# Query projection of an attention kernel: two tiles under one weight load, with the first normalization a step further ahead

## The edit

From tile 8 on (the ninth), the queries of tiles t and t+1, t even, are made together: each weight block is loaded once and 256 columns pass under it, of two neighbouring slots of the turned input. The turned input `n1T` therefore has four slots in place of two, and the sums lie in two neighbouring PSUM banks, `ps_q` and the bank that was spare. In steps with an even k TensorE makes the queries of k+2 and k+3, in odd ones none. To have tile k+3 ready, the load, the first statistics, the first normalization and the turning of `n1` run one step earlier for all tiles. VectorE still takes one tile of queries per step, with the same number of elements. The order of the other stages is the same.

```diff
-        n1T = sb("n1T", [P, 2, 2, C, P], F16)
+        n1T = sb("n1T", [P, 4, 2, C, P], F16)
...
-        ps_q = ps("ps_q", [P, D])
+        ps_pair = ps("ps_pair", [P, 2, D])
...
-        ps_spare = ps("ps_spare", [P, D])
+        ps_q, ps_spare = ps_pair[:, 0], ps_pair[:, 1]
...
+        PAIRED = TPB
...
+        def queries_of(b, t):
+
+            if at(b, t) < PAIRED:
+                return ps_q.rearrange("p (c n) -> p c n", n=P)
+            return ps_pair[:].rearrange("p h (j m n) -> p (h j) m n", m=2, n=P)[:, :, t % 2]
...
             def turn_n1(b, t):
 
                 due(sp, (n1_lo, at(b, t) + 1),
-                    (q_made, at(b, t) - 1), alone=True)
-                sp.dma_start_transpose(n1T[:, t % 2].rearrange("p a c n -> p (a c) n"),
+                    (q_made, at(b, t) - 3), alone=True)
+                sp.dma_start_transpose(n1T[:, t % 4].rearrange("p a c n -> p (a c) n"),
...
-            step = staged((-8, load), (7, store), (3, turn_o), (-4, turn_n1), (5, turn_n2), (0, turn_p))
+            step = staged((-9, load), (7, store), (3, turn_o), (-5, turn_n1), (5, turn_n2), (0, turn_p))
...
-            step = staged((6, n2_rest), (-1, q_rest), (-4, n1_rest), (5, deviation2), (-2, add_bo), (6, add_bias),
-                          (-7, deviation1))
+            step = staged((6, n2_rest), (-1, q_rest), (-5, n1_rest), (5, deviation2), (-2, add_bo), (6, add_bias),
+                          (-8, deviation1))
...
-            step = staged((-5, first_norm), (-2, place_keys), (0, exponentials), (0, p_high), (-5, n1_high), (5, second_norm),
+            step = staged((-6, first_norm), (-2, place_keys), (0, exponentials), (0, p_high), (-6, n1_high), (5, second_norm),
...
-                         in0=ps_q[:].rearrange("p (c n) -> p c n", n=P), scalar=factors[:, QUERY:QUERY + 1],
+                         in0=queries_of(b, t), scalar=factors[:, QUERY:QUERY + 1],
...
-            step = staged((-7, stat1), (7, result), (0, maximum), (0, shift), (2, reciprocals), (-2, take_q),
-                          (2, take_o), (3, o_rest), (4, residual), (-2, next_keys), (-7, moments1), (0, p_rest), (4, stat2),
+            step = staged((-8, stat1), (7, result), (0, maximum), (0, shift), (2, reciprocals), (-2, take_q),
+                          (2, take_o), (3, o_rest), (4, residual), (-2, next_keys), (-8, moments1), (0, p_rest), (4, stat2),
                           (4, moments2))
...
+            def queries_paired(b, t):
+
+                if t % 2 == 1 and at(b, t) > PAIRED:
+                    return
+                if at(b, t) < PAIRED:
+                    queries(b, t)
+                    return
+                if at(b, t) == PAIRED:
+                    pe.wait_ge(peak_taken, len(SHARED))
+                for turn in range(2):
+                    due(pe, (n1_turned[turn], rounds(b, t) * 16 + 16))
+                due(pe, (q_kept, at(b, t)))
+                for j in range(C):
+                    to = ps_pair[:, j // 2, 2 * P * (j % 2):2 * P * (j % 2) + 2 * P].rearrange("p (m n) -> p m n", n=P)
+                    for c in range(C):
+                        for i, (left, right) in enumerate(PASSES):
+                            last = pe.matmul(to, WqT[:, left, c, P * j:P * j + P], n1T[:, t % 4:t % 4 + 2, right, c],
+                                             start=(c == 0 and i == 0), stop=(c == C - 1 and i == 2))
+                last.then_inc(q_made, 2)
...
-            step = staged((-2, queries), (2, values), (4, project), (-1, scores), (6, forward))
+            step = staged((-2, queries_paired), (2, values), (4, project), (-1, scores), (6, forward))
```

More of the change, by code:

```diff
@@ L169, in xattn_ffn_kernel @@
         n2T = sb("n2T", [P, 2, 2, C, P], F16)
-        ps_q = ps("ps_q", [P, D])
+        ps_pair = ps("ps_pair", [P, 2, D])
         ps_proj = ps("ps_proj", [P, D])
         ps_ffn = ps("ps_ffn", [P, D])
-        ps_spare = ps("ps_spare", [P, D])
+        ps_q, ps_spare = ps_pair[:, 0], ps_pair[:, 1]
         ps_s = ps("ps_s", [P, 2, D])
         ps_o = ps("ps_o", [P, PAIRS, P])
-        banks = [ps_q[:], ps_proj[:], ps_ffn[:], ps_spare[:], ps_s[:, 0, :], ps_s[:, 1, :],
+        banks = [ps_q, ps_proj[:], ps_ffn[:], ps_spare, ps_s[:, 0, :], ps_s[:, 1, :],
                  ps_o[:, 0:4, :].rearrange("p a b -> p (a b)"), ps_o[:, 4:8, :].rearrange("p a b -> p (a b)")]
@@ L268, in shared_peaks @@
             return ps_spare[:, P * (col % 4):P * (col % 4) + P]
+        def queries_of(b, t):
+            if at(b, t) < PAIRED:
+                return ps_q.rearrange("p (c n) -> p c n", n=P)
+            return ps_pair[:].rearrange("p h (j m n) -> p (h j) m n", m=2, n=P)[:, :, t % 2]
         def proj_bank(b, t):
-            return ps_spare if isinstance(b, int) and at(b, t) > T - 4 and (T - t) % 2 else ps_proj
+            return ps_spare if isinstance(b, int) and at(b, t) > T - 4 and (T - t) % 2 else ps_proj[:]
         def ffn_bank(b, t):
-            return ps_q if isinstance(b, int) and at(b, t) > T - 6 and (T - t) % 2 else ps_ffn
+            return ps_q if isinstance(b, int) and at(b, t) > T - 6 and (T - t) % 2 else ps_ffn[:]
         block = stack.enter_context(nc.Block())
@@ L400, in _ @@
             turn_p(0, 2)
+            turn_n1(0, 7)
             for k in range(3, TPB):
@@ L554, in _ @@
             deviation1(0, 9)
+            n1_rest(0, 8)
+            deviation1(0, 11)
             for t in range(6):
@@ L745, in _ @@
             q_high(0, 4)
+            first_norm(0, 8)
+            n1_high(0, 8)
             for n in range(C):
@@ L893, in result @@
                 due(dve, (x2b_made, at(b, t) + 1))
-                dve.scalar_tensor_tensor(out=row, in0=ffn_bank(b, t)[:], scalar=factors[:, FFN:FFN + 1], in1=row,
+                dve.scalar_tensor_tensor(out=row, in0=ffn_bank(b, t), scalar=factors[:, FFN:FFN + 1], in1=row,
                                          op0=ALU.mult, op1=ALU.add).then_inc(y_made, 1)
@@ L958, in residual @@
                 due(dve, (xb_made, at(b, t) + 1))
-                dve.scalar_tensor_tensor(out=row, in0=proj_bank(b, t)[:], scalar=factors[:, PROJ:PROJ + 1], in1=row,
+                dve.scalar_tensor_tensor(out=row, in0=proj_bank(b, t), scalar=factors[:, PROJ:PROJ + 1], in1=row,
                                          op0=ALU.mult, op1=ALU.add).then_inc(x2_made, 1)
@@ L1059, in _ @@
             p_rest(0, 2)
-            statistics(9)
+            statistics(9, 10)
             for n in range(C):
@@ L1201, in queries @@
                         for i, (left, right) in enumerate(PASSES):
-                            last = pe.matmul(ps_q[:, P * j:P * j + P], WqT[:, left, c, P * j:P * j + P], n1T[:, t % 2, right, c],
+                            last = pe.matmul(ps_q[:, P * j:P * j + P], WqT[:, left, c, P * j:P * j + P], n1T[:, t % 4, right, c],
                                              start=(c == 0 and i == 0), stop=(c == C - 1 and i == 2))
                 last.then_inc(q_made, 1)
+            def queries_paired(b, t):
[16 more added lines that the diff above has]
+                last.then_inc(q_made, 2)
             def values(b, t):
@@ L1227, in project @@
                     for i, (left, right) in enumerate(PASSES):
-                        last = pe.matmul(proj_bank(b, t)[:], oT[:, t % 2, left, c], WoT[:, right, c],
+                        last = pe.matmul(proj_bank(b, t), oT[:, t % 2, left, c], WoT[:, right, c],
                                          start=(c == 0 and i == 0), stop=(c == C - 1 and i == 2))
@@ L1238, in forward @@
                     for i, (left, right) in enumerate(PASSES):
-                        last = pe.matmul(ffn_bank(b, t)[:], n2T[:, t % 2, left, c], ffn[:, right, c],
+                        last = pe.matmul(ffn_bank(b, t), n2T[:, t % 2, left, c], ffn[:, right, c],
                                          start=(c == 0 and i == 0), stop=(c == C - 1 and i == 2))
                 last.then_inc(ffn_made, 1)
-            step = staged((-2, queries), (2, values), (4, project), (-1, scores), (6, forward))
+            step = staged((-2, queries_paired), (2, values), (4, project), (-1, scores), (6, forward))
             for c in range(2):
```

## The program it belongs to

```python
def xattn(query, key, value, ...):          # query: layernorm(x), key and value: ctx
    q = query @ Wq.T + bq; k = key @ Wk.T + bk; v = value @ Wv.T + bv
    # 16 heads of 32
    scores = einsum('bqhd,bkhd->bhqk', q, k) / sqrt(32)
    out = einsum('bhqk,bkhd->bqhd', softmax(scores), v)
    return out.reshape(B, -1, 512) @ Wo.T + bo
x = x + xattn(layernorm(x), ctx, ctx, ...)
x = x + real(ifft(fft(layernorm(x)) @ w)) + bias
```

## The kernel as it stood

| What | Before |
|---|---|
| time, median of 3 runs | 700.53 us (700.08 to 700.57) |
| profiled execution: own time | 699.1 us |
| profiled execution: span | 697.2 us |
| TensorE matmul busy | 660.5 us (95%) |
| TensorE weight loads busy | 436.1 us (63%) |
| VectorE busy | 617.1 us (89%) |
| ScalarE busy | 409.4 us (59%) |
| GpSimd busy | 569.6 us (82%) |
| query matmuls, 3072 | 183.3 us busy |
| mean granted clock of TensorE | 0.99 |

### Its profile

How to read it: one execution, slowest core, us unless ns; L and a number is a source line. 1 busy time by engine, 2 the same in 40 slices (tenths; PEclk the granted TensorE clock), 3 DMA queues, 4 the chain that set the end, 5 groups by cost and what they waited for, 6 DMA issues and landing times.

```text
span 697.2 us, 19583 instructions
## 1 busy us (share of the span) xinstructions
PE 660.5 (95%) x7820; PEld 436.1 (63%) x7820; DVE 617.1 (89%) x926; ACT 409.4 (59%) x560; POOL 569.6 (82%) x660
## 2 busy tenths in 40 slices
PE   7895897999999999999999999999999999999996
PEld 3564674666666666666666666666666666666442
DVE  2976799999999999999999999989998999898964
ACT  2546557655666665676665676556766566754531
POOL 4396547989989998998999998998898999986652
PEclk9997999999999999999999999999999999999999
DMA  8963267899999999999999999999999999988884
GB/s 288 330 149 83 31 135 149 131 197 214 190 200 198 200 195 196 185 207 181 182 187 208 201 201 195 201 185 187 197 196 168 194 202 190 183 164 159 161 154 135
DMA packets 349502, 127.45 MB, mean 183 GB/s; under 512 B 337634, under 2 KB 337762, under 8 KB 349156
## 3 DMA queue, kind: packets, MB, share of 16 engines
q1 hardware_dynamic: 349412, 126.21, 94.9%
HBM read 25.51 MB, written 16.78 MB: 61 GB/s over the span
## 4 chain that ended last, share of the span: by engine, by line
PE 53%; DMA 12%; DVE 11%; POOL 8%; SPq 8%; issue 5%; ACT 2%; DVEq 0%; ACTq 0%; POOLq 0%
PE ps_ffn L1239 14%; PE ps_q L1202 14%; PE ps_proj L1228 14%; DMA oT<-o_parts 6%; PE ps_s L1189 4%; PE ps_o L1216 4%; DMA rows<-in_x_dram 3%; SPq L371 3%; POOL n_parts L445 3%; DMA mirror<-in_w_halves_dram 2%; DVE most L911 2%; DVE o_parts L784 1%; SPq L364 1%; SPq L329 1%; DMA n2T<-n_parts 1%
## 5 line engine op out<-in xcount | busy, mean ns | idle before, releaser
L1202 PEld LDWEIGHTS ps_q<-n1T,WqT 128*128 128x128 f16 x3072 | 177.6, 98 | 16.1 <-DMA n1T<-n_parts 1.1
L445 POOL TENSOR_TENSOR n_parts<-n,n_parts 128x512 f16<-128x512 f32 x125 | 159.7, 1278 | 31.8 <-ACT n_parts L583 31.5
L1202 PE MATMUL ps_q<-n1T,WqT 128*128 128x128 f16 x3072 | 183.3, 220 | 1.3 <-DMA n1T<-n_parts 0.9
L685 ACT ACTIVATE prob<-shifted,factors 128x1024 f32<-128x1024 f32 x64 | 73.5, 1148 | 179.1 <-DVE shifted L917 179.1
L1228 PE MATMUL ps_proj<-WoT,oT 128*128 128x512 f16 x744 | 170.8, 379 | 6.0 <-DMA oT<-o_parts 6.0
L1239 PE MATMUL ps_ffn<-ffn,n2T 128*128 128x512 f16 x732 | 169.7, 382 | 2.2 <-DMA n2T<-n_parts 2.2
L1228 PEld LDWEIGHTS ps_proj<-WoT,oT 128*128 128x128 f16 x744 | 68.4, 98 | 80.6 <-DMA oT<-o_parts 7.2
L1239 PEld LDWEIGHTS ps_ffn<-ffn,n2T 128*128 128x128 f16 x732 | 67.1, 98 | 82.6 <-DMA n2T<-n_parts 3.4
L511 POOL TENSOR_TENSOR rows<-rows,bias_rows 128x512 f32<-128x512 f32 x64 | 107.6, 1683 | 0.0
L947 DVE SCALAR_TENSOR_TENSOR prob_parts<-prob,prob_parts 128x1024 f16<-128x1024 f32 x64 | 88.2, 1378 | 5.9 <-ACT prob_parts L691 5.8
L445 POOL TENSOR_TENSOR qT<-q_sum,qT 128x512 f16<-128x512 f32 x64 | 76.2, 1191 | 18.9 <-ACT qT L583 18.9
(11 more groups left out here) (115 smaller groups left out, 786.6 us busy)
## 6 DMA issues: line engine op xcount, KB each, us to landing
rows<-in_x_dram SPq DMA_DIRECT2D x32, 512.0 KB, 5.0
out_dram<-rows SPq DMA_DIRECT2D x31, 512.0 KB, 5.5
ctx_raw<-in_ctx_dram SPq DMA_DIRECT2D x4, 256.0 KB, 5.5
wk_raw<-in_Wk_dram SPq DMA_DIRECT2D x4, 256.0 KB, 6.2
ffn<-in_Wq_dram SPq DMA_DIRECT2D x1, 1024.0 KB, 7.3
n1T<-n_parts SPq DMA_TRANSPOSE x64, 4.2
wv_raw<-in_Wv_dram SPq DMA_DIRECT2D x1, 1024.0 KB, 7.2
wo_raw<-in_Wo_dram SPq DMA_DIRECT2D x1, 1024.0 KB, 8.4
```

The source lines that it names most:

```text
L445: return pool.tensor_tensor(to, whole, high, ALU.subtract)
L1202: last = pe.matmul(ps_q[:, P * j:P * j + P], WqT[:, left, c, P * j:P * j + P], n1T[:, t % 2, right, c], start=(c == 0 and i == 0), stop=(c ...
```

## Timing with the edit

Run time went up by 4.8%.

| | Before | After |
|---|---|---|
| median | 700.37 us (6 runs, 699.35 to 701.45) | 736.08 us (6 runs, 730.70 to 739.32) |
| ratio | | 1.0483 (95%: 1.0453 to 1.0513) |
| profiled execution: own time | 699.1 us | 731.24 us |
| profiled execution: span | 697.2 us | 729.2 us |
| mean granted clock | 0.99 | 0.979 |

The kernel became slower: by 4.8% in the ratio of the table, by 35.7 us (5.1%) in the medians. The profiled execution is one of the two quickest of the six, so its trace shows some 32 of the 36 us; the three slowest had a granted clock of 0.969 to 0.970.

The account below looks back on a forecast made before the run. TensorE, busy for 98.96 of 100 us, was taken to bound the kernel. Wider matmuls were to save 3 us and slow loops to lose 3 to 6 us in all, giving 701.5 us, range 696 to 708.

Parts of the forecast that it names:

- the right kind of loop: Even step's late values, one full VectorE step, odd step's scores, then TensorE's 9.51 us: 18.4 to 19.1 us plus about 0.2 us.
- the saving: Query matmuls on TensorE: a pair takes 5.25 us in place of 5.36 us, 0.11 us for each of 28 pairs, 3 us in all.
- VectorE's term: VectorE's full step from the late reciprocal to the end of the next shift: 9.55 us in one step, about 8.9 us average.
- the slow half of the loops: These loops, and those with the next batch's keys, were to lose 0.2 to 1 us each, 3 to 6 us in all.
- The rival forecast: VectorE's average step keeps the loop mostly under TensorE's 18.83 us, the gain holds, 697.5 us; chance of faster 0.32.

## Looking back

### Why the prediction was wrong

The prediction named the right kind of loop and the right side, and sized the loop wrongly. It said that the wide matmuls save 3 us, that an even step made 2.6 us longer delays VectorE, that one full step of VectorE must then end before the odd step's scores can start, and that this loop costs a little more than the saving: 701.5 us, 696 to 708 us. The time was 736.08 us, 35.7 us above before. The step that failed is the size of VectorE's term, above all where the next batch's keys are made; the cause is that GpSimd's subtractions came to lie beside VectorE's work in that step.

- **The saving is right in the trace.** 48 matmuls of 256 columns hold TensorE for 5.24 us (415.38 to 420.62 us), 109.2 ns each, where 5.25 us were forecast. The Trainium skill, page "TensorE: Matmul & The Clock Gate", section "Wait — 56ns, not 53.3ns?", gives columns divided by 2.4 GHz plus about 2.5 ns, an estimate of 109.2 ns for 256 columns; the trace agrees. With each pair done as two times 128 columns the kernel took 737.79 us, so the form of the matmul is not the cause.
- **The pairing is the cause, through the uneven step.** With everything of the change but the pairing the kernel took 705.63 us. In pairs VectorE's reciprocal waits 1.4 us for the late values, its residual 0.56 us for the late projection, and the next scores wait for its shift. The prediction had the loop begin at the end of the values; it begins one product later, at the end of the projection. With the values put ahead of the queries on TensorE the kernel still took 728.96 us, and VectorE waited 20.4 us for the projection in 300 us.
- **The failed step: VectorE's part was taken from an average.** The prediction took 8.9 us of work from the busy share (93.12% of a step of 9.47 us is 8.82 us, so its own lower end is 18.3 us), 9.55 us at most, and let the slow half of the loops and those with keys lose 0.2 to 1 us. From the start of the reciprocal to the end of the next shift VectorE took 9.81 us in an ordinary pair (402.09 to 411.90) and 12.39 us with keys (202.17 to 214.56), its wait of 0.56 us for the projection included. But VectorE's work is not the same in even and odd steps. In the loop the rest of the probabilities takes 2.0 us, not 1.2 us, and the two key operations 2.60 us, not 0.87 us, because GpSimd subtracts at the same time. Most ordinary pairs take about 19.45 us in place of 18.94 us (some from 250 to 370 us, where the rest of the probabilities took 1.2 to 1.6 us, 18.9 to 19.2 us). Around the keys two pairs take 42.9 us (22.04 and 20.87 between scores), 4.0 us more than two of 19.45 us and 5.0 us more than four steps of the kernel before. Four of the seven batches take 42.6 to 43.0 us in this way; at 287 us, where the keys took 0.86 us, the pair took 19.9 us.
- **The main cause, with its number.** Moving only the keys one step earlier, where they take 0.9 to 1.2 us and lie off this loop, gave 712.26 us, 23.8 us less; 12.9 of the 35.7 us were left. Moving only the statistics, so that GpSimd is not subtracting then, kept the keys in the loop, brought them to 0.87 us, and shortened VectorE's stretch from the residual to the end of the shift from 9.80 to 7.19 us; the waits before the scores went from 17.1 us to 0.2 us in 440 us, in part because other waits hid them. One pair with keys took 19.42 us there in place of 22.05 us. That kernel still took 730.41 us, since 20.7 us of waits for the turned output came up in the odd steps, so the collision is shown as the cause of the long loop, not as something that could be taken away for free.
- **Where the collision comes from.** GpSimd makes the deviation of two tiles in every second step. Before, that was the even one, in which it waited for VectorE while VectorE made keys and rest. The change moves that stage one step ahead, so it lands in odd steps. The prediction looked at the lead only as time in hand, not as a change of parity.
- **A term that was missing: the clock.** After four waits of 3.14 to 3.16 us before the scores the next 5 us had a granted clock of 0.66 to 0.71, and scores and forward took 4.88 to 5.00 us in place of 3.37 us: 1.5 to 1.6 us for each of these four batches. After the first such wait, 3.51 us at 134 us, the clock stayed at 1.00.
- **A term that was missing: the start.** ScalarE's first norm of tile 8 stands ahead of four copies that VectorE needs, and waits 2.91 us for GpSimd; VectorE waits 4.54 us. With the two instructions put behind the copies the version without pairing fell from 705.63 to 701.74 us (6.2 and 1.7 us above the kernel before as timed beside each).
- **The rival forecast did not come either.** It had the loop stay below TensorE's 18.83 us and the kernel at 697.5 us. Even with half of the rest of the probabilities left out and the keys moved, pairs took 702.86 us, and the version without pairs with the same cut 698.78 us.
- **Open.** Of the 6.6 us between early keys and no pairing, half of one operation of VectorE removed 2.6 us; the other 4.1 us are only partly seen, as waits of the projection for the turned output. Putting the values ahead of the queries (728.96 us) and shortening the loop by another order (723.78 us) moved the wait to the projection and to VectorE itself, so no reordering tried brought a paired kernel under 700 us.

### What to carry to other kernels

Doing the work of two steps at once saves only what the merged instructions save, and it takes the whole lump out of the time left for every loop between engines that starts late in the long step. Price such a loop from the rows of that very step, with what the other engines do beside it, and not from a busy share. And when a stage that runs every second step is moved by one, ask what it now falls beside.

### What the runs showed of the hardware

VectorE's key operations took 0.48 us each beside an idle GpSimd and about 1.3 us each beside its subtractions; the subtraction of 128x512 on GpSimd took 1.16 us alone and up to 2.14 us then. In the trace of the kernel after, the rows at 205 to 210 us read as turns: the two key operations end at 208.03 us, 0.3 us after the subtraction of 206.41 us does, and the rest of the probabilities ends at 210.13 us, 1.08 us after the subtraction of 207.71 us does, which is about the 1.19 us that it takes alone.

The Trainium skill, page "SBUF — State Buffer", section "Who interferes with whom", says that a VectorE instruction with two SBUF inputs contends with a GpSimd instruction that reads SBUF, over a port pair that is held as an exclusive lock. The trace agrees, with the 0.87 us that became 2.60 us; operations of VectorE that read PSUM kept their time, as the shift with 1.22 to 1.23 us.

The clock fell to the lower level after four waits of 3.14 to 3.16 us of a TensorE that had been at full clock (granted clock 0.66 to 0.71 in the next 5 us), and was back at 1.00 in the 5 us after that. It did not fall after waits of 3.51 us and 2.02 us in the same trace.
